# Second edge stage of a graph network: segment sums accumulated in PSUM by harmonic, in an accumulator of two planes

## The edit

Instead of computing all pairs of harmonic and block and picking later, `segment` computes the wanted ones alone. Per quad it issues, for each harmonic k and within it for each tile t, one matmul with the 8 columns of SS of that harmonic as weights: for k = 0 on blocks 0 to 3 of Q (256 columns), for k = 1 to 3 on two blocks (128 columns), added in PSUM onto block 0 and block k of the result. Q's block order changes for that. The result is 256 columns wide on 8 partitions of each tile's 32; the other 24 are cleared once. `collect` becomes one copy of 128 x 256, `turn` two plain transpositions of 128 x 128, `add1` works on two planes (128 x 16), and the accumulator has two planes in place of five. The linear layer is then block-diagonal: two matmuls of 128 columns a node tile in place of five accumulating ones of 256.

```diff
-NA = 5
+NA = 2
...
-        EV = a3.take(2 * 9 * H).rearrange("p (g b c) -> p g b c", g=2, c=H)
+        EV = a3.take(2 * D).rearrange("p (g c) -> p g c", g=2)
...
-        turned = ps[:, 5, 0:32 * NA]
-        pick = ident.rearrange("p (t k w) -> p k t w", t=4, k=4)
+        turned = ps[:, 5, 0:P * NA]
...
-            return turned.rearrange("p (h w) -> p h w", h=NA)[:, :, WIN * t:WIN * t + WIN]
+            return turned.rearrange("p (h w) -> p h w", h=NA)[:, :, 32 * t:32 * t + WIN]
...
-                sg = ps[:, 4, :].rearrange("p (b c) -> p b c", c=H)
-                act.activation(EV[:, par, 0:4, :], sg[:, 0:4, :], ACT.Copy)
-                act.activation(EV[:, par, 4:9:2, :], sg[:, 5:8, :], ACT.Copy)
-                act.activation(EV[:, par, 5:8:2, :], sg[:, 4:5, :].broadcast_to([P, 2, H]), ACT.Copy).then_inc(S["s_ev"], 1)
+                act.activation(EV[:, par, :], ps[:, 4, 0:D], ACT.Copy).then_inc(S["s_ev"], 1)
...
-            act.memzero(acc1[:, 3:NA, :]).then_inc(S["s_acc1"], 1)
+            act.memzero(acc1[:, 1:NA, :]).then_inc(S["s_acc1"], 1)
...
-                for t in range(4):
-                    mm = pe.matmul(ps[32 * t:32 * t + 32, 4, :],
-                                   SS[:, slot // 2, slot % 2 * 4 + t, :, :].rearrange("p k w -> p (k w)"),
-                                   Q[:, par, t, :], start=True, stop=True)
+                q = Q[:, par, :, :].rearrange("p t (b c) -> p t b c", c=H)
+                for k in range(4):
+                    for t in range(4):
+                        o = ps[32 * t:32 * t + WIN, 4, 0:D].rearrange("p (b c) -> p b c", c=H)
+                        x = q[:, t, 0:4, :]
+                        if k:
+                            o, x = o[:, 0:k + 1:k, :], q[:, t, k + 3:8:4 - k, :]
+                        mm = pe.matmul(o, SS[:, slot // 2, slot % 2 * 4 + t, k, :], x, start=(k == 0), stop=(k == 3),
+                                       skip_group_check=True)
                 mm.then_inc(S["s_seg1"], 1)
...
-                for m, (b, k) in enumerate(((7, 3), (5, 2), (4, 1), (0, 0), (2, 0))):
-                    tr = pe.matmul(turned[:, 32 * m:32 * m + 32], EV[:, par, b:b + 2, :].rearrange("p b c -> p (b c)"),
-                                   pick[:, k, :, :], start=True, stop=True)
+                for h in range(NA):
+                    tr = pe.transpose(turned[:, h * P:(h + 1) * P], EV[:, par, h * P:(h + 1) * P], ident)
...
-                        mm = pe.matmul(ps[:, 4 + i % 4, t * D:(t + 1) * D], acc1[:, h, (2 * i + t) * P:(2 * i + t + 1) * P],
-                                       wl[:, h, :], start=(h == 0), stop=(h == NA - 1))
+                        mm = pe.matmul(ps[:, 4 + i % 4, t * D + h * P:t * D + (h + 1) * P],
+                                       acc1[:, h, (2 * i + t) * P:(2 * i + t + 1) * P], wl[:, h, :], start=True, stop=True)
...
-            dve.memset(acc1[:, 0:3, :], 0.0).then_inc(S["s_acc1"], 1)
+            dve.memset(acc1[:, 0:1, :], 0.0).then_inc(S["s_acc1"], 1)
...
-                dve.memset(EV[:, 1, :, :], 0.0)
+                dve.memset(ps[:, 4, 0:D], 0.0)
+                dve.memset(EV[:, 1, :], 0.0)
...
-                        return dve.tensor_tensor(q[:, :, 0:5:4, :], tp[:, :, 0:2, :],
+                        return dve.tensor_tensor(q[:, :, 0:8:7, :], tp[:, :, 0:2, :],
...
-                    return dve.tensor_tensor(q[:, :, 4 * part - 3:4 * part, :],
+                    return dve.tensor_tensor(q[:, :, 3 * part - 2:3 * part + 1, :],
...
-    A["wl"] = wl.reshape(128, NA * D)
+    A["wl"] = blocks([g1("W_lin0")] + [g1("W_lin1")] * 3)
```

More of the change, by code:

```diff
@@ L252, in build @@
         r4 = Area(ring, 2432, 6720)
-        wl = vacc[:, 0:NA * D].rearrange("p (h c) -> p h c", h=NA)
+        wl = vacc[:, 0:NA * P].rearrange("p (h c) -> p h c", h=NA)
         bdb = r4.take(256).rearrange("p (k c) -> p k c", k=2)
@@ L1610 @@
     A["m4"] = np.tile(g1("M4"), (2, 1))
-    wl = np.zeros((2, 64, NA, 4, 64), np.float32)
-    w0, w1 = g1("W_lin0"), g1("W_lin1")
-    for half, h, c in ((0, 0, 3), (0, 1, 2), (1, 2, 1), (1, 3, 1), (0, 4, 2), (1, 4, 3)):
-        wl[half, :, h, c] = w1
-    for half, h in ((1, 0), (1, 1), (0, 2), (0, 3)):
-        wl[half, :, h, 0] = w0
-    A["wl"] = wl.reshape(128, NA * D)
+    A["wl"] = blocks([g1("W_lin0")] + [g1("W_lin1")] * 3)
     A["wc"] = np.tile(np.concatenate([g1("Wc0").T.reshape(-1), g1("Wc1").T.reshape(-1)]), (128, 1))
```

## The computation

```python
r = silu(silu(silu(edge_rbf @ M1) @ M2) @ M3)
tpw = (r @ M4).reshape(-1, 4, C)
x0, x1 = up0[snd], up1[snd]
m0e = tpw[:,0]*x0*sh0 + tpw[:,3]*einsum('ecx,ex->ec', x1, sh1)/sqrt(3)
m1e = tpw[:,1]*x0*sh1 + tpw[:,2]*x1*sh0
msg0 = segment_sum(m0e, rcv); msg1 = segment_sum(m1e, rcv)
A0 = msg0 @ W_lin0;  A1 = einsum('ncx,cd->ndx', msg1, W_lin1)
```

## Baseline

| | |
|---|---|
| median of three runs | 1863.68 us (1863.09 to 1864.45) |
| the profiled execution's span, first to last instruction | 2285.7 us |
| instructions in the profile | 35842 |
| busy PE / PEld / DVE / ACT / POOL | 1697.3 / 981.8 / 951.6 / 654.0 / 956.8 us |
| mean granted clock of TensorE | 0.776 of full speed |

### One profiled run, no edit

The page is one execution under the profiler, slowest core; times in us unless marked ns, Lnnn a source line. Parts: engine busy times, 40 slices in busy tenths (PEclk is TensorE's granted clock), DMA queues, the critical chain, the costliest instruction groups (busy, mean ns, idle before and its releaser), DMA issues.

```text
span 2285.7 us, 35842 instructions
## 1 busy us (share of the span) xinstructions
PE 1697.3 (74%) x11519; PEld 981.8 (43%) x11519; DVE 951.6 (42%) x2352; ACT 654.0 (29%) x2149; POOL 956.8 (42%) x1008
## 2 busy tenths in 40 slices
PE   3567677776777765757768787878778887889699
PEld 1344344444444443523434343444334443447448
DVE  5234334433332324724434343444444434446583
ACT  2222222222222221423333233333333323222330
POOL 0656565655555551044444444444444444420000
PEclk8577787787887786867867677777777767679799
DMA  5222222222222221232222222222222222210001
GB/s 181 64 58 58 61 63 57 63 62 63 58 63 62 63 58 38 91 100 65 64 69 63 62 64 69 68 62 69 62 66 70 69 70 69 69 41 19 1 0 36
DMA packets 78941, 142.23 MB, mean 62 GB/s; under 512 B 25483, under 2 KB 33963, under 8 KB 78249
## 3 DMA queue, kind: packets, MB, share of 16 engines
q0 software_dynamic: 40128, 81.99, 14.1%
q1 hardware_dynamic: 38632, 57.99, 8.5%
HBM read 135.22 MB, written 4.67 MB: 61 GB/s over the span
## 4 chain that ended last, share of the span: by engine, by line
PE 43%; another core or an unknown queue 26%; DVE 13%; issue 9%; ACT 6%; DVEq 2%; DMA 1%; SPq 0%; ACTq 0%
PE ps L936 6%; PE ps L944 5%; PE ps L766 4%; PE ps L923 4%; DVE arena L1356 4%; PE ps L954 3%; PE ps L1093 2%; PE ps L1084 2%; PE ps L968 2%; DVE arena L1223 2%; PE ps L1024 2%; PE ps L793 2%; ACT wfT L587 1%; DVE arena L1354 1%
## 5 line engine op out<-in xcount | busy, mean ns | idle before, releaser
L423 POOL DMA_INDIRECT arena<-utab,src x500 | 474.1, 948 | 683.9 <-DVE arena L1356 420.2
L413 POOL DMA_INDIRECT ring<-mtab,src x500 | 480.5, 961 | 391.7 <-issue 185.5
L1223 DVE TENSOR_TENSOR arena<-ps,ring 128x1024 f32<-128x1024 f32 x125 | 153.1, 1225 | 486.8 <-ACT ring L480 232.9
L936 PE MATMUL ps<-arena 64*128 64x256 f32 x1016 | 203.1, 534 | 146.5 <-DVE arena L1356 88.9
L572 ACT ACTIVATE arena<-ps 128x512 f32<-128x512 f32 x193 | 116.7, 604 | 615.8 <-PE ps L923 353.7
L1346 DVE TENSOR_TENSOR arena<-arena,ps 128x40 f32 x512 | 100.4, 196 | 439.2 <-remote 279.7
L954 PEld LDWEIGHTS ps<-small,arena 128*128 128x128 f32 x1270 | 193.6, 234 | 94.6 <-issue 88.0
L766 PE MATMUL ps<-arena,ring 128*64 128x128 f32 x2000 | 197.9, 333 | 41.5 <-issue 41.0
L1356 DVE TENSOR_TENSOR arena<-ps,arena 128x768 f32<-128x768 f32 x252 | 228.4, 948 | 0.0
L923 PE MATMUL ps<-arena 64*64 64x256 f32 (+1 forms) x1544 | 168.3, 513 | 73.5 <-ACT arena L572 54.1
L944 PE MATMUL ps<-arena 128*32 128x512 f32 x1008 | 208.6, 842 | 10.9 <-issue 8.6
(11 more groups left out here) (223 smaller groups left out, 2035.7 us busy)
## 6 DMA issues: line engine op xcount, KB each, us to landing
arena<-in_eaT SPq DMA_DIRECT2D x125, 256.0 KB
ring<-mtab,src POOLq DMA_INDIRECT x500
arena<-utab,src POOLq DMA_INDIRECT x500
arena<-in_rbf SPq DMA_DIRECT2D x132, 32.0 KB
ring<-in_fw SPq DMA_DIRECT2D x2, 1024.0 KB, 5.8
utab<-arena SPq DMA_DIRECT2D x1, 2048.0 KB, 7.5
XT<-in_xT SPq DMA_DIRECT2D x2, 1000.0 KB
arena<-in_x SPq DMA_DIRECT2D x1, 1920.0 KB, 9.6
```

Of the source, the lines that this page charges most:

```text
L413: pool.indirect_dma_start(MR[:, n % 4, k, 0:H], None, mtab, bass.IndirectOffsetOnAxis(ap=src[:, 4 * n + k:4 * n + k + 1], axis=0)).then_in ...
L423: pool.indirect_dma_start(G1[:, n % NSLOT, k, :], None, utab, bass.IndirectOffsetOnAxis(ap=src[:, 4 * n + k:4 * n + k + 1], axis=0)).then_ ...
L936: mm = pe.matmul(ps[:, 2 + h, a * D:(a + 1) * D], R3[hs, c:c + P], m4[hs, :], start=True, stop=True)
L1223: dve.tensor_tensor(RM[:, n % 2, :, :, :], ps[:, 1, 0:P].rearrange("p (t q) -> p t q", t=4).unsqueeze(3).broadcast_to([P, 4, KH, WIN]), SW ...
```

## Timing with the edit

Change in run time: -5.5%.

The changed kernel takes **1763.03 us** (median of 4 runs, 1755.02 to 1765.67) beside 1863.38 us of the kernel before (1863.04 to 1864.45): a ratio of 0.9454, 95% interval 0.9435 to 0.9473. The forecast was 1789, its own range 1755 to 1815.

A forecast was written before the change was run, and what follows sets the result against it. PE's own work was taken as the bound, with DVE and POOL close at full clock. Loop 60 us (82 traced, scaled) plus tail 15 gave 75: 1863.7 - 75 = 1789 us, own range 1755 to 1815, wider range 1725 to 1845.

The forecast's parts named there:

- Scaling 82 us to 60: Loop: the traced gain of 82 us scaled by 0.815 and rounded down to 60 us for unprofiled runs.
- PE's own work: Loop, turn and segment: net -0.69 us of PE time a quad at full clock, -1.28 at half.
- What of it lands: Loop: of PE's saving, 1.02 us a quad at half clock and 0.25 at full reach the time.
- collect at zero: Loop, between segment and turn: fewer copies gain nothing, as PE has other work; up to 0.4 us a quad without it.
- additions at 0.1 us a quad: Loop, DVE: additions of 16 elements instead of 40 each take 25 ns less, 0.1 us a quad.
- The linear layer: Behind the loop: fewer, shorter matmuls let DVE's polynomial start 16.2 us earlier; counted as 15 us, bounds 12 and 16.
- The rival that the loop would stay at half speed: Loop: PE has less to do, waits more and stays at 1.2 GHz; about 1890 us, chance 0.07.
- Strided output: Segment: small matmuls of k = 1 to 3 writing two separated runs stream slower; 1845 or about 1900 us, chance 0.06.
- Not side by side: Segment: column groups with 8-column weights run one after the other, 4.3 us at full clock; over 2200 us, chance 0.03.
- The rule that was weighed against the change: Segment: weight loads overlap matmuls only with differing row groups, so six added loading steps would cost most full-clock PE gain.
- More than forecast: Loop: all of PE's saving lands, 126 us, and 16 behind it; about 1720 us, chance 0.15.
- held elsewhere: Loop: mix1's chain, gathers and DVE set the period; loop gives 20 us, tail 15; about 1830 us, chance 0.12.

The follow-up runs named there:

- experiment 9: Changed kernel with segment, collect, turn and additions back in their old sizes, only the linear layer new: 1837.19 us, ratio 0.9858.
- adds_five: Changed kernel with DVE's additions back at 40 elements and an accumulator of five planes: 1749.8 us, ratio 0.9416.
- chain_old: Changed kernel with collect, turn and additions all as long as before, segment and linear layer still new: 1835.6 us, ratio 0.9869.
- reciprocal_late: Changed kernel with DVE's reciprocal for mix1 moved behind the products of the next quad: 1681.81 us, ratio 0.9021.

## Afterwards

### Why the prediction was right, and which steps were wrong

**The sum.** 1789 forecast, 1763 measured: 100 us won in place of 75. The loop won 88.7 us where 60 were counted, and that is where the difference lies; the steps that sized it, below, were wrong in both directions. Scaling 82 us to 60 wasn't what failed. With the usual clock of 0.83, 34% of the time is at half speed, 43 quads in the prediction's way of counting, and its own terms give 43 x 1.02 + 83 x 0.25 = 65 us without any scaling. (That way of counting takes a share of time for a share of quads; quads at half speed are longer, so there are fewer of them, which makes the sum smaller still.) That the unscaled 97 us come near the measured 100 is luck.

**PE's own work: right for one quad, right over the loop by luck.** At full clock turn saved 0.86 us (0.90 predicted) and segment costs 0.20 (0.21). PE's busy time in the loop fell by 128 us where all of it, 66 x 1.28 + 60 x 0.69, was to be 126. But turn fell by 117 us where 66 x 1.71 + 60 x 0.90 = 167 was meant, segment rose by 15 where it was 41, and 26 us are other steps at a higher clock, for which the sum has no term.

**What of it lands: right for two places, wrong as a rule.** DVE and POOL were to leave 0.25 us of a full-clock quad; places 2 and 4 gained 0.21 and 0.24. That DVE and POOL were the reason was read from rows and not tried. The other term, 0.8 of PE's saving at half speed, took the loop's mean busy share for a share that lands. With the clocks of the table, the two terms give 0.82, 0.51, 0.25, 0.31, 0.31, 0.45 and 0.82 us for places 0 to 6; measured were 0.71, 1.13, 0.21, 0.91, 0.24, 1.69 and 0.04. Place 6 is at half speed most of the time and gave nothing; PE is idle for half of it. Places 1 and 3, where PE was busy for 99% or more, gave all of PE's saving and more. By part: undoing turn costs 49 us of the 106 that it puts on PE, and undoing segment gives 23 us.

**collect at zero: wrong.** The prediction gave PE's layer and mix1 as its cover and 0.4 us a quad (50 us) as the price without it. Undoing it costs 20 us in the median, under half of what it was to cost without cover. The prediction looked only at what lies between collect and turn. What the trace shows as delayed is on ACT's own queue: the silu for which PE's weights wait (10.7 us more of that wait), and at place 5 the square root for which DVE waits (67.6 us in place of 61.3). The traced run is only 3 us longer than the changed kernel's, so that these delays make up the 20 us is argued, not shown.

**additions at 0.1 us a quad: too much.** The term was sized right on DVE (25 ns each, 12 us over the loop) and no run shows it reaching the time. DVE idles in front of the additions anyway (169.8 us in the changed kernel's loop), which may be why.

**The linear layer: right,** 15 predicted, 13 to 15 measured. DVE starts 13.7 us earlier, not 16.2: the linear layer took 9.94 us in place of 7.31, at a granted clock of 0.73, which the lower bound of 12 had for its reason.

**Place 5: not seen.** It gained 1.69 us a quad, 30 us in all, the largest of the cycle, and the prediction has no term for it. It is the quad of DVE's wait for the square root: the trace of the kernel before showed that wait too (85.6 us over 15 waits in front of L1374; 68.3 over 16 recorded again), and the prediction spoke of "mix1's chain" without opening it. Its wait changed little, though (68.3 to 61.3 us). What changed at this place is the granted clock, 0.87 to 0.99, and that in the odd cycles.

**The clock: the level was wrong and the sign of the rival too.** "Near 0.74" came from the one odd recording. The rival that the loop would stay at half speed (1890 us) had the direction wrong: with less for PE to do the loop's granted clock rose, 0.83 to 0.87. It rose at places 1, 3, 4 and 5; places 0 and 6, where most of the half-speed time lies, stayed at 0.58 to 0.66. Some of this goes with the new segment at place 5 (experiment 9); the cause isn't shown.

**The rivals of a price.** Strided output fell, and the prediction has its condition half wrong: the matmuls of k = 1 write blocks 0 and 1, which are neighbours; only those of k = 2 and 3 write two runs of 64 columns apart (and those of k = 1 and 2 read two runs apart). So the trace holds both kinds side by side. In the 101 segments at full clock the next four records start 109 ns after the four before, whether of k = 1, 2 or 3, and 213 ns in the 16 at half. The 32 records take 1.27 and 2.32 us, one stream each. The Trainium skill (PSUM, Partial Sum Buffer, Specifications) says that any non-contiguous access pattern slows matmuls significantly; this trace disagrees for runs of 64 fp32 columns. "Not side by side" fell by the same lines (it needed over 4 us). The rule that was weighed against the change fell too: 32 weight loads in place of 8, all on the same rows of the array, and segment is 0.20 us longer, what the added streams explain without any load showing. The Trainium skill (TensorE: Matmul & The Clock Gate, Part 3, The mechanism) ties the overlap to a differing row group, and in the same section also allows it for loads into a background weight buffer. These loads differ in their columns only and are hidden, so the row group alone doesn't decide; which mechanism hides them no run shows.

"More than forecast" (1720) and "held elsewhere" (1830) each had a part of the truth: the first at places 1 and 3, the second at place 6.

### What to carry to other kernels

Record the kernel before a second time when the profiled span isn't the unprofiled time: a clock share or a wait that only one recording shows belongs to that recording, and every term that uses it is off. Look also at which of the timed runs was the profiled one: a trace of the one short run can't explain what the others lost.

What a shorter step on the busy engine is worth depends on how idle that engine is at that place of the loop, and a mean busy share doesn't say it. Find the loop's real period first (here 14 quads): one cycle that looks typical can be of the kind in which nothing changes.

Work on an engine that is mostly idle isn't free when something for the busy engine stands behind it in the same queue; read that queue, not only the engine's load. And look through the in-order queue of each engine for one instruction that waits for a long detour over another engine: moving this one behind the next quad's products was worth 79 us, nearly as much as the whole change, and nothing of the arithmetic changed.

### What the runs showed of the hardware

- One execution under the profiler had a span of 2285.7 us, a second of the same kernel 1864.8; the 26 timed runs of that kernel beside the changed one and the experiments took 1856.7 to 1868.46 us.
- In the cycle shown first, the granted clock falls from 0.99 to 0.50 from a quad in which PE idles for 2.4 of 8.3 us to one in which it idles for 2.5 of 4.8, and it is 0.54 through the next, in which PE is busy for 5.80 of 5.80 us. A wait can thus be dearer than its length: with 46 us less of DVE's wait the loop was 79 us shorter, 32.5 of them the same PE work in less busy time, at a clock of 0.94 in place of 0.87.
- More work on PE can come without a longer time: with the old collect and turn the longer segment went with a clock of 0.89 in place of 0.84, and the time was the same (1835.6 and 1837.19 us). At place 5 of the odd cycles all three recordings with the old segment have a lower clock (0.65 to 0.73) than all eight with the new one and the reciprocal in its old place (0.81 to 1.00). The cause is open.
- Runs of one kernel can spread by more than an effect: adds_five took 1738.27 to 1761.29 us and chain_old 1828.91 to 1843.5, the shorter runs with a mean clock higher by about 0.01; changed and reciprocal_late spread by 11 and 2 us. Differences under some 12 us between such kernels are left open here.
- The 32 matmul records of the new segment, with weights of 8 columns in four column groups, take 1.27 us at full clock: the four groups run side by side, and each group streams its 256 + 3 x 128 columns in two records each, one after the other. No time for the 32 weight loads shows in it. Output in two runs of 64 fp32 columns costs no more than output in one run (109 ns a step at full clock, 213 at half).
